# A keys-by-values product laid out in four column quarters, with the row copy written by VectorE

## The chip, the cores and the metric

The kernel runs on 1 core of one Trainium2 chip. The metric is device time in microseconds (us) of one execution; lower is better. TensorE (PE) multiplies, its weight loads are listed apart (PEld); VectorE is DVE, ScalarE is ACT, GpSimd is POOL, and SyncE (SP) issues transfers.

## What is computed

A gated attention block and a feed-forward block on 16 sequences of 256 tokens with 128 features, added to the input. Cut to the part around the change:

```python
lin_kv  = einsum('bgnd,bgne->bde', lk, vg) / n      # n = 256, d = 32, e = 256
lin_out = einsum('bgnd,bde->bgne', lq, lin_kv)
out     = gate * (quad_out + lin_out)
```

`lk` are the rotated linear keys, `vg` the values, `lq` the linear queries. `lin_kv` is one 32x256 matrix for each sequence.

## The kernel before

The 4096 tokens are cut into 8 units of 512 (two sequences of 256). The order of the work of each engine is written out by hand, with semaphores between the engines; the loop over units `u` is software-pipelined, so that the stages of unit u+1 lie between those of unit u. PE runs, for each unit: `scores`, `linear_keys`, `transposes(u+1)`, `mix_keys`, `receptance`, `project_qk(u+1)`, `keys_by_values(u)`, `quadratic(u)`, `linear(u)`, `rotary_heads(u+1)`, `project_gate(u+1)`, `mix_values`, `project_output`, `project_values(u+1)`.

The stages that matter here:

- `keys_by_values` (L991 to L999) multiplies the 32 key columns of a token tile with 256 value columns, for two token tiles `t` and two sequences `b`. Each product is made twice, for two of the four 32-row bands of the PSUM bank `p_kv`, so that the matrix of a sequence stands on 64 partitions as two equal copies. Each fp32 product appears as two records in the trace.
- `high_kv` (ACT, L771 to L777) evicts each sequence's 64 partitions, scaled by 1/256, into `kvs[0:64]` in the fp32r type: rows 0 to 31 are the high part and rows 32 to 63 the copy.
- `low_kv` (DVE, L513 to L519) writes the low part, which is PSUM times 1/256 minus the high part, into `kvs[64:96]`, one instruction for each sequence.
- `linear` (PE, L1008 to L1017) multiplies the 96 rows of `kvs` with 96 rows of queries `lqs` (high, low, copied high), and accumulates on the quadratic part. It waits for `kv_ready`, and so does `rotary_heads` (L926), which reuses the bank.
- `quadratic` (PE, L1001 to L1006) stands on PE between `keys_by_values` and `linear` and needs nothing of `kvs`.

ACT's order is `keys_relu` (L763), `sigmoid` (L769), `silu_qk(u+1)` (L690), `high_kv`, `normalize(u+2)` (L676), `output_bias` (L798), then `move_heads(u+1)` (L704), which waits for `rotary_heads`. DVE's order is `output(u-1)` (L554), `low_kv`, `gate` (L527), which waits for `linear`, `flip_ratios`, `mix` (L497, L502), `feed_forward`. POOL's order is `rstd3s` (L374), `residuals` (L353), `rstds(u+2)` (L296), `shifts`, `half_ratios`, `rotary_inputs(u+1)` (L333, writes `Z`), `steps(u+1)` (L326, writes `step`), `ratios` (L319), `squares` (L360, writes `kact`), `low_queries(u+1)` (L344), `rests` (L367). SP's and ACT's transfers are not touched.

Of the kernel before, what the change touches and what calls it, by code (L numbers as in the profile page):

```python
# [5 lines left out]
ALU = mybir.AluOpType  # L6
ACT = mybir.ActivationFunctionType
AXIS = mybir.AxisListType
F32 = mybir.dt.float32
# [3 lines left out]
P = 128  # L13
SEQ = 256
D = 128
QK = 32
E = 256
EC = E // P
# [3 lines left out]
NB = UNIT // SEQ  # L22
# [3 lines left out]
BLOCK = 32  # L26
HT = NT // 2
MAX_REL = 32
WARM = 13
EPS = 1e-5  # L30

# [14 lines left out]
def block_kernel(nc, x, weights, vectors, rows, consts, out):  # L46
# [8 lines left out]
    with ExitStack() as ctx:  # L55
        def sb(name, shape, dt=F32):
            return ctx.enter_context(nc.sbuf_tensor(name, shape, dt))

        def sem(name):
            return ctx.enter_context(nc.semaphore(name))  # L60
# [59 lines left out]
        lk = sb("lk", [P, NT, QK])  # L120
        v = sb("v", [P, NT, E])
# [3 lines left out]
        kvs = sb("kvs", [3 * QK, NB, E], F32R)  # L125
# [66 lines left out]
        kv_done, kvh_ready, kv_ready = sem("kv_done"), sem("kvh_ready"), sem("kv_ready")  # L192
# [229 lines left out]
        def _(dve):  # L422
# [89 lines left out]

            def low_kv(u):  # L513
                for b in range(NB):
                    dve.wait_ge(kvh_ready, NB * u + b + 1)
                    dve.scalar_tensor_tensor(out=kvs[2 * QK:3 * QK, b, :],  # L516
                                             in0=p_kv[2 * b * QK:(2 * b + 1) * QK, 0:E],
                                             scalar=1.0 / SEQ, in1=kvs[0:QK, b, :].bitcast(F32),
                                             op0=ALU.mult, op1=ALU.subtract).then_inc(kv_ready, 1)  # L519

            def gate(u):
                dve.wait_ge(g_ready, EC * (u + 1))
# [92 lines left out]
            for u in range(units):  # L615
                if u == 0:
                    linear_keys(0)
                    low_part(1)
                    variances(2)
                    rescale(1)  # L620
                    output_means()
                    low_kv(0)
                else:
                    if u + 2 < units:
                        stats(u + 2)
                        variances(u + 2)
                    out_norm(u - 1)
                    linear_keys(u)
                    if u + 1 < units:
                        low_part(u + 1)  # L630
                        rescale(u + 1)
                    output(u - 1)
                    low_kv(u)
                if u + 1 < units:
                    gate(u)
                    if u + 2 < units:
                        flip_ratios(u + 2)
                    mix(u + 1)
                    feed_forward(u)

            u = final
# [3 lines left out]
            for b in range(NB):  # L645
                at = slice(b * SEQ, (b + 1) * SEQ)
# [24 lines left out]
        def _(act):  # L671
# [99 lines left out]
            def high_kv(u):  # L771
                act.wait_ge(kv_done, u + 1)
                if u:
                    act.wait_ge(att_done, EC * u)
                for b in range(NB):
                    act.activation(kvs[0:2 * QK, b, :], p_kv[2 * b * QK:2 * (b + 1) * QK, 0:E],  # L776
                                   ACT.Identity, scale=1.0 / SEQ).then_inc(kvh_ready, 1)  # L777

            def centre_output():

# [46 lines left out]
            for u in range(units):  # L827
                silu_values(u)
                if u == 0:
                    copy_queries(0)  # L830
                scores_relu(u)
                if u + 1 < units:
                    high_part(u + 1)
                scores_square(u)
                keys_relu(u)
                sigmoid(u)
                if u + 1 < units:
                    silu_qk(u + 1)
                high_kv(u)
                if u == 0:  # L840
                    centre_output()
                if u + 2 < units:
                    normalize(u + 2)
                output_bias(u, [p_o] if u < final else p_last)
                if u + 1 < units:
                    move_heads(u + 1)
                    silu_gate(u + 1)
                    value_biases(u + 1)
# [14 lines left out]
        def _(pe):  # L863
# [3 lines left out]
            def warm_up():  # L867

                pe.wait_ge(idle_ready, 1)
                for i in range(WARM):  # L870
                    pe.matmul(ps[:, (0, 1, 6)[i % 3], :], idle[:],  # L871
# [53 lines left out]

            def rotary_heads(n):  # L926
                if n:
                    pe.wait_ge(kv_ready, NB * n)
                else:
                    pe.wait_ge(heads_built, 4)  # L930
                    pe.wait_ge(rope_loaded, 16)
                    pe.wait_ge(row_ready, 1)
                pe.wait_ge(Z_ready, n + 1)
                pe.matmul(p_heads, heads[:], Z[:].rearrange("p b n -> p (b n)"), start=True, stop=True  # L934
                          ).then_inc(heads_done, 1)
# [55 lines left out]
            def keys_by_values(u):  # L991
                pe.wait_ge(v_ready, 2 * (u + 1))
                pe.wait_ge(lk_ready, u + 1)
                for t in range(2):
                    for b in range(NB):
                        for r in (2 * b, 2 * b + 1):
                            last = pe.matmul(p_kv[r * QK:(r + 1) * QK, 0:E], lk[:, 2 * b + t, :],  # L997
                                             v[:, 2 * b + t, :], start=(t == 0), stop=(t == 1))
                last.then_inc(kv_done, 1)  # L999

            def quadratic(u):  # L1001
# [6 lines left out]
            def linear(u):  # L1008
                pe.wait_ge(lq_ready, u + 1)
                pe.wait_ge(lq_copied, 16 * (u + 1))  # L1010
                pe.wait_ge(kv_ready, NB * (u + 1))
                for c in range(EC):
                    for b in range(NB):
                        last = pe.matmul(p_att[:, c, b * SEQ:(b + 1) * SEQ], kvs[:, b, c * P:(c + 1) * P],  # L1014
                                         lqs[:, b * SEQ:(b + 1) * SEQ], start=False, stop=True,
                                         skip_group_check=True)
                    last.then_inc(att_done, 1)  # L1017
# [27 lines left out]
            project_qk(0)  # L1045
            project_gate(0)
            rotary_heads(0)
            transposes_mixed()
            project_values(0)

            for u in range(units):
                scores(u)
                linear_keys(u)
                if u + 1 < units:
                    transposes(u + 1)
                mix_keys(u)
                receptance(u)
                if u + 1 < units:
                    project_qk(u + 1)
                keys_by_values(u)  # L1060
                quadratic(u)
                linear(u)
                if u + 1 < units:
                    rotary_heads(u + 1)
                    project_gate(u + 1)
                mix_values(u)
                project_output(u, [p_o] if u < final else p_last)
                if u + 1 < units:
                    project_values(u + 1)
# [57 lines left out]
```

## Time and profile before

| what | us |
|---|---|
| median of 3 runs (lowest to highest) | 128.41 (128.25 to 128.83) |
| the profiled execution, its own time | 129.74 |
| its span, first to last instruction | 127.1 |
| PE busy | 119.8 (94%) |
| ACT, DVE, POOL busy | 94.5, 90.7, 83.4 |

The mean granted TensorE clock of the span is 0.992 of full speed. Busy shares are averages over the whole span; which wait ends a stage is read from the timeline and the chain of waits. In a chain, a line on an engine counts from the end of the piece before it; in a timeline, consecutive instructions of one line are merged, with their count behind an x, and the time in brackets is the idle time of the engine ahead of them with what ended it.

### The profile page before, as it was taken

The page shows a single profiled execution, that of the slowest core. Times are in us where ns is not written, and L with a number is a line of the kernel's source. Part 1 is how long each engine was busy: PE and PEld are TensorE (multiplying, and loading weights), DVE is VectorE, ACT ScalarE, POOL GpSimd, SP SyncE. Part 2 cuts the span into 40 slices and gives each one's busy share as a digit, 9 for nine tenths or more (in the row PEclk, how much of TensorE's full clock was granted, in tenths as well). Part 3 has the DMA queues.
Part 4 walks back from the last instruction along what each step waited for, and adds up shares of the span by engine and source line. Part 5 has one row for each costly group of instructions (what it writes and reads, how often), then busy time and mean ns, then how long its engine had stood idle before and what let it go on. Part 6 is the DMA issues. An engine that isn't in the chain of part 4 may idle for free.

```text
span 127.1 us, 3007 instructions
## 1 busy us (share of the span) xinstructions
PE 119.8 (94%) x963; PEld 94.7 (75%) x963; DVE 90.7 (71%) x301; ACT 94.5 (74%) x194; POOL 83.4 (66%) x101
## 2 busy tenths in 40 slices
PE   6979999999999999999999999999999999999950
PEld 2445777788689978797679868997779767986940
DVE  0677997799757974887667875797485666478573
ACT  1638798996889788877889598978887783877240
POOL 5456349964995499476976499449948736665061
PEclk9999999999999999999999999999999999999996
DMA  4964320024021602033202502030204011100202
GB/s 113 286 128 160 95 103 8 0 71 139 5 85 30 166 11 88 14 95 101 60 27 53 154 8 83 21 103 0 83 10 104 19 41 41 46 0 0 85 0 85
DMA packets 12545, 8.64 MB, mean 68 GB/s; under 512 B 2193, under 2 KB 10898, under 8 KB 12530
## 3 DMA queue, kind: packets, MB, share of 16 engines
q1 hardware_dynamic: 10672, 6.80, 18.3%
q10 hardware_dynamic: 1858, 1.66, 5.2%
q8 instruction: 7, 0.11, 0.4%
q14 instruction: 8, 0.07, 0.2%
HBM read 5.36 MB, written 2.11 MB: 59 GB/s over the span
## 4 chain that ended last, share of the span: by engine, by line
PE 82%; ACT 10%; issue 4%; DVE 2%; ACTq 0%; POOL 0%; DVEq 0%; POOLq 0%
PE ps L1005 11%; PE ps L1035 9%; PE ps L997 6%; PE ps L977 6%; PE ps L987 6%; PE ps L934 5%; PE ps L871 4%; PE ps L902 4%; PE ps L909 4%; PE ps L1024 4%; PE ps L906 3%; PE ps L962 3%; PE ps L907 3%; PE ps L944 3%; PE ps L1014 3%
## 5 line engine op out<-in xcount | busy, mean ns | idle before, releaser
L344 POOL TENSOR_TENSOR lqs<-qb,lqs 32x512 fp32r<-32x512 f32 x8 | 10.3, 1293 | 13.4 <-ACT lqs L711 10.5
L1005 PEld LDWEIGHTS ps<-a,v 128*128 128x128 f32 x128 | 14.9, 191 | 3.3 <-issue 3.3
L1005 PE MATMUL ps<-a,v 128*128 128x128 f32 x128 | 16.4, 281 | 0.0
L1035 PE MATMUL ps<-wo,gated 128*128 128x128 f32 x128 | 15.7, 276 | 0.1
L1035 PEld LDWEIGHTS ps<-wo,gated 128*128 128x128 f32 x128 | 14.9, 192 | 0.3 <-issue 0.3
L374 POOL TENSOR_TENSOR rstd<-var,mhalf 128x4 f32<-128x4 f32 x7 | 7.1, 1018 | 10.6 <-DVE var L548 10.6
L527 DVE TENSOR_TENSOR gated<-ps,g 128x512 f32<-128x512 f32 x14 | 9.0, 686 | 7.1 <-PE ps L1014 7.1
L367 POOL TENSOR_TENSOR rest<-ffn,xb 128x512 f32<-128x512 f32 x8 | 10.2, 1280 | 5.4 <-DVE ffn L535 4.8
L906 PE MATMUL ps<-xhi,whi 128*128 128x512 f32 x24 | 12.9, 538 | 0.7 <-issue 0.7
L741 ACT ACTIVATE v<-ps 128x512 f32<-128x512 f32 x16 | 9.4, 594 | 5.1 <-PE ps L946 4.4
L296 POOL TENSOR_TENSOR rstd<-var,mhalf 128x8 f32<-128x8 f32 x7 | 11.6, 1655 | 1.8 <-DVE var L442 1.5
L723 ACT ACTIVATE g<-ps,pbias 128x512 f32<-128x512 f32 x16 | 10.8, 676 | 0.9 <-issue 0.5
L516 DVE SCALAR_TENSOR_TENSOR kvs<-ps,kvs 32x256 fp32r<-32x256 f32 x16 | 6.7, 419 | 6.7 <-ACT kvs L776 6.5
L987 PEld LDWEIGHTS ps<-w,xr 128*128 128x128 f32 x64 | 8.4, 191 | 3.8 <-issue 3.7
L554 DVE SCALAR_TENSOR_TENSOR Y<-o,rstd,rest 128x128 f32<-128x128 f32 x32 | 10.7, 395 | 0.0
L333 POOL TENSOR_TENSOR Z<-s,cst 64x512 f32<-64x512 f32 x7 | 8.8, 1263 | 2.4 <-ACT s L690 2.4
L353 POOL TENSOR_TENSOR xb<-X,row 128x512 f32<-128x512 f32 x8 | 10.2, 1273 | 0.0
L944 PE MATMUL ps<-whi,xhi 128*128 128x256 f32 x32 | 9.7, 302 | 0.2 <-ACT ps L732 0.2
L676 ACT ACTIVATE xa<-X,shift,rstd 128x128 f32<-128x128 f32 x24 | 9.8, 483 | 0.0
L909 PE MATMUL ps<-xlo,whi 128*128 128x512 f32 x24 | 9.6, 399 | 0.0
L326 POOL TENSOR_TENSOR step<-xnT 128x512 f32<-128x512 f32 x8 | 8.3, 1032 | 2.0 <-DVE xnT L469 2.0
L907 PE MATMUL ps<-xhi,wlo 128*128 128x512 f32 x24 | 9.4, 392 | 0.0
(108 smaller groups left out, 314.7 us busy)
## 6 DMA issues: line engine op xcount, KB each, us to landing
X<-in_x SPq DMA_DIRECT2D x7, 256.0 KB, 4.5
Q<-ratio_rows SPq DMA_DIRECT2D x7, 256.0 KB, 3.4
out_y<-Y SPq DMA_DIRECT2D x7, 256.0 KB, 2.2
lqs<-lqs ACTq DMA_DIRECT2D x8, 64.0 KB, 2.0
ratio_rows<-qT SPq DMA_DIRECT2D x28, 0.5 KB
kb<-kl ACTq DMA_DIRECT2D x7, 64.0 KB, 2.0
w<-in_weights SPq DMA_DIRECT2D x1, 320.0 KB, 9.8
w<-in_weights SPq DMA_DIRECT2D x1, 288.0 KB, 3.4
```

Of the source, the lines that this page charges most:

```text
L296: pool.tensor_tensor(rstd[n % 2][:], var[n % 2][:], mhalf[:], ALU.pow).then_inc(rstd_ready, 1)
L344: pool.tensor_tensor(lqs[QK:2 * QK, :], qb[0:QK, :], lqs[0:QK, :].bitcast(F32), ALU.subtract).then_inc(lq_ready, 1)
L353: pool.tensor_tensor(xb[:], X[u % NX][:], ln2b.unsqueeze(1).to_broadcast([P, NT, D]), ALU.add).then_inc(xb_ready, 1)
L554: dve.scalar_tensor_tensor(out=Y[u % 2][:, t, :], in0=o1[:, t, :], scalar=rstd3[:, t:t + 1], in1=rest[:, t * D:(t + 1) * D], op0=ALU.mult, ...
L723: act.activation(g[n % 2][:, c, :], p_g[:, c, :], ACT.Silu, bias=pbias[:, c:c + 1]).then_inc(g_ready, 1)
L906: pe.matmul(dst, whi[:, at:at + P], xhi[:], start=True, stop=False)
L907: pe.matmul(dst, wlo[:, at:at + P], xhi[:], start=False, stop=False)
L909: return pe.matmul(dst, whi[:, at:at + P], xlo[:], start=False, stop=True)
L944: pe.matmul(dst, xhi[:, at], whi[:, wv], start=False, stop=False, skip_group_check=True)
L987: last = pe.matmul(p_r[:, tile(t)], xr[:].rearrange("p b n -> p (b n)")[:, tile(t)], w[:, W_R:W_R + D], start=True, stop=True)
L1005: pe.matmul(p_att[:, c, tile(t)], v[:, t, c * P:(c + 1) * P], a2[:, t, :], start=(t == 0), stop=False, skip_group_check=True)
L1035: last = pe.matmul(bank[:, tile(t)], gated[:, c, tile(t)], wo[:, c, :], start=False, stop=(c == EC - 1), skip_group_check=True)
```

## The change

The 4 bands of the PSUM bank now hold the four pairs of sequence `b` and feature half `c`, each 32 rows by 128 columns, each computed once. ACT evicts four pieces of 32x128 into `kvs[0:32]`; DVE computes four low parts of 32x128 into `kvs[64:96]`, and then copies `kvs[0:32]` as a whole (32 x 512) to `kvs[32:64]`. `linear` and `rotary_heads` wait for five signals for each unit in place of two.

```diff
+KV = NB * EC + 1
             def low_kv(u):
                 for b in range(NB):
-                    dve.wait_ge(kvh_ready, NB * u + b + 1)
-                    dve.scalar_tensor_tensor(out=kvs[2 * QK:3 * QK, b, :],
-                                             in0=p_kv[2 * b * QK:(2 * b + 1) * QK, 0:E],
-                                             scalar=1.0 / SEQ, in1=kvs[0:QK, b, :].bitcast(F32),
-                                             op0=ALU.mult, op1=ALU.subtract).then_inc(kv_ready, 1)
+                    for c in range(EC):
+                        at = slice((EC * b + c) * QK, (EC * b + c + 1) * QK)
+                        wide = slice(c * P, (c + 1) * P)
+                        dve.wait_ge(kvh_ready, EC * (NB * u + b) + c + 1)
+                        dve.scalar_tensor_tensor(out=kvs[2 * QK:3 * QK, b, wide], in0=p_kv[at, 0:P],
+                                                 scalar=1.0 / SEQ, in1=kvs[0:QK, b, wide].bitcast(F32),
+                                                 op0=ALU.mult, op1=ALU.subtract).then_inc(kv_ready, 1)
+                dve.tensor_copy(kvs[QK:2 * QK, :, :], kvs[0:QK, :, :]).then_inc(kv_ready, 1)
             def high_kv(u):
                 for b in range(NB):
-                    act.activation(kvs[0:2 * QK, b, :], p_kv[2 * b * QK:2 * (b + 1) * QK, 0:E],
-                                   ACT.Identity, scale=1.0 / SEQ).then_inc(kvh_ready, 1)
+                    for c in range(EC):
+                        at = slice((EC * b + c) * QK, (EC * b + c + 1) * QK)
+                        act.activation(kvs[0:QK, b, c * P:(c + 1) * P], p_kv[at, 0:P], ACT.Identity,
+                                       scale=1.0 / SEQ).then_inc(kvh_ready, 1)
             def rotary_heads(n):
-                    pe.wait_ge(kv_ready, NB * n)
+                    pe.wait_ge(kv_ready, KV * n)
             def keys_by_values(u):
                 for t in range(2):
                     for b in range(NB):
-                        for r in (2 * b, 2 * b + 1):
-                            last = pe.matmul(p_kv[r * QK:(r + 1) * QK, 0:E], lk[:, 2 * b + t, :],
-                                             v[:, 2 * b + t, :], start=(t == 0), stop=(t == 1))
+                        for c in range(EC):
+                            last = pe.matmul(p_kv[(EC * b + c) * QK:(EC * b + c + 1) * QK, 0:P],
+                                             lk[:, 2 * b + t, :], v[:, 2 * b + t, c * P:(c + 1) * P],
+                                             start=(t == 0), stop=(t == 1))
             def linear(u):
-                pe.wait_ge(kv_ready, NB * (u + 1))
+                pe.wait_ge(kv_ready, KV * (u + 1))
```

## Rows read from the trace of the kernel before

**Rows 1.** The page: busy time of each engine, and the chain by engine.

```profile
PE 119.8 (94%) x963; PEld 94.7 (75%) x963; DVE 90.7 (71%) x301; ACT 94.5 (74%) x194; POOL 83.4 (66%) x101
...
PE 82%; ACT 10%; issue 4%; DVE 2%; ACTq 0%; POOL 0%; DVEq 0%; POOLq 0%
```

**Rows 2.** The chain that ended last, unit 3: start us, us, what.

```profile
53.36 0.89 PE ps L1024 x8
...
61.47 1.00 PE ps L997 x16
62.47 1.98 PE ps L1005 x16
64.46 0.48 PE ps L1014 x4
64.94 0.86 PE ps L934 x2
```

**Rows 3.** L997 alone in four stretches of unit 3: length, PE busy, PEld busy, clock.

```profile
61.39:61.60 0.21, 0.20 (x4) 0.16 (x8) 1.00 0.00 0
61.60:61.82 0.22, 0.22 (x8) 0.13 (x4) 1.00 0.39 74
...
62.03:62.25 0.22, 0.22 (x10) 0.00 (x0) 1.00 0.00 0
```

**Rows 4.** The timeline of unit 3 on ACT, DVE and PEld: start us, us, what.

```profile
61.53 0.68 ACT L690 ACTIVATE s<-ps,pbias 64x512 f32<-64x512 f32 x1
...
62.54 0.78 ACT L776 ACTIVATE kvs<-ps 64x256 fp32r<-64x256 f32 x2 [0.33 <-PE ps L997]
63.23 1.64 ACT L676 ACTIVATE xa<-X,shift,rstd 128x128 f32<-128x128 f32 x4
...
60.89 1.13 DVE L554 SCALAR_TENSOR_TENSOR Y<-o,rstd,rest 128x128 f32<-128x128 f32 x4
62.95 0.87 DVE L516 SCALAR_TENSOR_TENSOR kvs<-ps,kvs 32x256 fp32r<-32x256 f32 x2 [0.93 <-ACT kvs L776]
...
64.18 0.54 PEld L1014 LDWEIGHTS ps<-lqs,kvs 96*128 96x128 f32 x4
```

**Rows 5.** Single lines over the span: duration ns min/median/max, first and last start.

```profile
L776 ACT ACTIVATE kvs<-ps x16: 377/378/380, 20.6 to 117.4; 64x256 fp32r<-64x256 f32 x16
...
L516 DVE SCALAR_TENSOR_TENSOR kvs<-ps,kvs x16: 415/419/422, 21.0 to 117.9; 32x256 fp32r<-32x256 f32 x16
...
L857 ACT ACTIVATE squared<-ps x4: 277/277/277, 121.6 to 122.9; 128x128 f32<-128x128 f32 x4
...
L510 DVE COPY lk<-ps x8: 280/281/293, 17.3 to 114.0; 128x128 f32<-128x128 f32 x8
...
L469 DVE COPY xnT<-ps x1: 679/679/679, 14.2 to 14.2; 128x512 f32<-128x512 f32 x1
...
L440 DVE TENSOR_SCALAR var<-mv x8: 171/262/686, 4.5 to 83.9; 128x4 f32<-128x4 f32 x8
...
L497 DVE SCALAR_TENSOR_TENSOR xk<-step,vec,xnT x8: 711/716/1985, 16.0 to 107.5; 128x512 f32<-128x512 f32 x8
```

**Rows 6.** The timeline around 120.4 us, from the chain: DVE's signal to PE.

```profile
119.54 0.77 DVE gated L648 x2
120.31 0.14 issue
120.44 1.58 PE ps L1035 x12
```

**Rows 7.** The timeline of POOL in units 0, 3 and 6, with L1014 of units 0 and 6.

```profile
21.01 1.26 POOL L333 TENSOR_TENSOR Z<-s,cst 64x512 f32<-64x512 f32 x1
22.24 1.03 POOL L326 TENSOR_TENSOR step<-xnT 128x512 f32<-128x512 f32 x1
...
22.28 0.54 PEld L1014 LDWEIGHTS ps<-lqs,kvs 96*128 96x128 f32 x4
...
62.50 1.27 POOL L333 TENSOR_TENSOR Z<-s,cst 64x512 f32<-64x512 f32 x1
63.73 1.03 POOL L326 TENSOR_TENSOR step<-xnT 128x512 f32<-128x512 f32 x1
...
104.96 1.03 POOL L326 TENSOR_TENSOR step<-xnT 128x512 f32<-128x512 f32 x1
105.96 1.03 POOL L360 TENSOR_TENSOR kact<-kr 128x512 f32<-128x512 f32 x1
...
105.62 0.54 PEld L1014 LDWEIGHTS ps<-lqs,kvs 96*128 96x128 f32 x4
```

**Rows 8.** The timeline of DVE and POOL from 24 to 30 us.

```profile
24.23 1.99 DVE L497 SCALAR_TENSOR_TENSOR xk<-step,vec,xnT 128x512 f32<-128x512 f32 x1
...
28.71 0.69 DVE L440 TENSOR_SCALAR var<-mv 128x4 f32<-128x4 f32 x1
...
24.38 1.28 POOL L353 TENSOR_TENSOR xb<-X,row 128x512 f32<-128x512 f32 x1
...
28.08 1.28 POOL L367 TENSOR_TENSOR rest<-ffn,xb 128x512 f32<-128x512 f32 x1
```

**Rows 9.** The timeline of POOL behind unit 3.

```profile
67.73 1.27 POOL L344 TENSOR_TENSOR lqs<-qb,lqs 32x512 fp32r<-32x512 f32 x1 [1.82 <-ACT lqs L711]
```

## The prediction

> **What bounds the kernel now.** I read the busy times and the chain by engine first, then the chain in order of time through one unit (unit 3, counted from 0; units 1 to 6 repeat it), then the timelines of ACT, DVE and POOL there. PE is busy for 94% of the span and makes up 82% of the chain [rows 1]; in unit 3 the chain is PE from end to end, with `keys_by_values`, `quadratic`, `linear` and `rotary_heads` directly behind one another [rows 2]. So time taken out of PE's product is a gain as long as `linear` finds its operand ready. That operand goes PE, ACT, DVE, PE beside `quadratic`'s 1.98 us, and the timeline shows how tight this is: the first eviction starts at T = 62.54, DVE's second low part ends at 62.95 + 0.87 = 63.82, and `linear`'s first weight load is at 64.18 = T + 1.64 [rows 4]. Less the 0.14 us from a DVE end to PE's start [rows 6], 0.22 us is left.
>
> **PE: a gain of 0.42 us.** The product runs in four rounds of 0.215 us (61.39 to 62.25), four 32-column groups at a time [rows 3]. A round now streams 128 columns in place of 256; L1024 streams 128 in 0.89 / 8 = 0.11 us [rows 2]. Four rounds are 0.44 in place of 0.86, so the product ends 0.42 us earlier, and PE would reach `linear` at 64.18 - 0.42 = 63.76. The most that the change can bring is therefore 8 x 0.42 = 3.4 us.
>
> **ACT: four evictions for two.** Eviction can start at T - 0.42 = 62.12. ACT's L690 in front ends at 61.53 + 0.68 = 62.21, and starts may overlap the end before by about 0.10 (L676: four of 0.48 in 1.64), so 62.12 just fits [rows 4]; if not, up to 0.09 is lost. A 128-column eviction takes 0.28 (L857) [rows 5]. The two of today, of 0.378 each, fill 0.78, so they don't overlap but stand 0.02 apart [rows 4, 5]; the new ones read from a new 32-row band each time in the same way, so I take steps of 0.30: ends at 0.28, 0.58, 0.88 and 1.18 behind 62.12. That is 63.30, where the second ends today at 63.32, so `normalize` and what follows on ACT come no later.
>
> **DVE: four low parts for two.** A 256-column one takes 0.419; the slope between L510 and L469 is (679 - 281) / 384 = 1.04 ns a column, so 128 columns take 0.419 - 0.133 = 0.286 [rows 5]. Today's pair fills 0.87, a step of 0.45, 0.03 over the duration [rows 4]: again no overlap, so steps of 0.32. First start 0.31 behind 62.12, the fourth at 1.26, its end at 1.55; ACT's evictions are each done before DVE asks for them.
>
> **DVE: the copy, new.** It starts 1.58 behind 62.12, at 63.70. It reads and writes SBUF, 512 elements on 32 partitions, which no row shows. Bounds for it running alone: 0.28 (L510, a quarter of the elements) and 0.68 (L469, the same count, out of PSUM) [rows 5]. I take 0.41, a start-up as L510's with 256 steps, because of what L440 shows next. PE then starts `linear` at 63.70 + 0.41 + 0.14 = 64.25, against 64.18 today: the cover is used up and the PE gain is gone, +0.07 a unit.
>
> **The copy meets POOL.** This decides. L440 has one SBUF input and an SBUF output of 4 elements; it takes 0.17 at its shortest and 0.69 at 28.71, where it ends at 29.40, 0.04 behind the end (29.36) of POOL's L367, which was running when it came. L497, with two SBUF inputs, takes 0.71 undisturbed and 1.99 at 24.23: it ends at 26.22, 0.56 behind the end of POOL's L353 (25.66) [rows 5, 8]. L516, with one input in PSUM and one in SBUF, never changes (415 to 422 ns in 16), though POOL runs beside it [rows 5, 7]. So a DVE operation with a single SBUF input and SBUF output waits like one with two inputs, that is, it takes a second path to SBUF which POOL uses. The copy is of L440's kind. When it starts, at 63.70, POOL's L333 is ending (63.77) and L326 begins at 63.73, to 64.76 [rows 7]. L497 started 0.15 ahead of L353 and still lost to it [rows 8], so I let the copy lose to L326. What is left of it when POOL ends lies between 0.04 (L440) and 0.56 (L497, 512 elements one by one). An operation that takes two paths for one input can move its elements as two halves, so I take half of L497's: 0.28. The Trainium skill, "VectorE: DVE Perf Modes", section on mode 2x_2P, says that such an fp32 copy reads one tensor through both read ports, two elements a cycle; by it the remainder is an estimated 0.28, and by L497's whole 0.56 the forecast below would be 136.1.
>
> **The sum.** In unit 3 `linear` starts at 64.76 + 0.28 + 0.14 = 65.18, +1.00 against 64.18. POOL's chain hangs, through ACT and `rotary_heads`, on the same PE event as the product does, so the meeting repeats although units get longer. Units 2 to 5 have the same offsets to within 0.05: 4 x 1.00. In unit 0 the copy would start at 22.28 - 1.64 + 1.16 = 21.80, inside L333 (to 22.27) [rows 7]; waiting there ahead of L326, it takes the path between them: 22.27 + 0.42 = 22.69, +0.41; unit 1 likewise, +0.41. In unit 6 it would start at 105.14 inside L326 (to 105.99) [rows 7]: 106.41, +0.79. In unit 7 POOL is idle: +0.07. Sum 0.82 + 4.00 + 0.79 + 0.07 = 5.7 us. The profiled execution is 129.74, with 2.64 outside its span, and lies 1.33 above the median; the sum is made within its span and moves to the median unchanged: 128.41 + 5.7 = **134.1**.
>
> What is queued behind: on DVE the copy delays `gate`, which waits for `linear` anyway. On PE everything behind `linear` waits with it. POOL's operations held off by a copy lose at most 0.28, and POOL stands idle for 1.82 us ahead of L344 [rows 9]. SP's queue and all transfers are untouched. The extra signals, and `rotary_heads`' longer wait (it stands behind `linear`), cost nothing of their own.
>
> **The rivals.**
>
> B. The copy doesn't get in between two POOL operations that stand back to back: units 0 and 1 wait for L326 too (23.27 + 0.42 - 22.28 = +1.41 each), unit 6 for L360 (106.99 + 0.42 - 105.62 = +1.79): 2.82 + 4.00 + 1.79 + 0.07 = 8.7, 137.1. For it: L497 lost at such a joint [rows 8]; against: it may have asked too late. The Trainium skill's "SBUF — State Buffer", section "SBUF: two separate sides", has it that whichever operation starts first holds the shared ports for its whole length; by that B has no room in units 0 and 1.
>
> C. No meeting, since the copy moves one element at a time through one path: 0.68, `linear` at 63.70 + 0.68 + 0.14 = 64.52, +0.34 x 8 = 2.7: 131.1. For it: no copy within SBUF stands in the trace, and fp32r may be treated apart. Against: L440.
>
> D. The copy takes the second path ahead of POOL: +0.07 x 8 = 0.6, 129.0, no change. In units 2 to 5 its start and L326's are within 0.05, so 0.1 to 0.2 of error in my chain decides; units that fall either way give times between D and the forecast.
>
> E. Faster. The starts of the four evictions and low parts overlap, as those of L676 (0.10) and L554 (four of about 0.35 in 1.13, 0.09) do [rows 4]: steps of 0.18 on ACT and 0.20 on DVE, low parts from 0.31, copy at 1.15 behind 62.12 = 63.27, `linear` at 63.82, a gain of 0.36 x 8 = 2.9: 125.5. It decides if the steps fall under 0.24, and only where the copy doesn't wait for L333 as well, which runs until 63.77. Against: both pairs of today stand apart [rows 4].
>
> **How the numbers follow.** Forecast 0.47, B 0.13, C 0.17, D 0.15, E 0.08. Faster by over 0.5% (0.64 us, about what a measurement of this kernel can tell from no change) is E: 0.08; within it is D: 0.15; slower the rest: 0.77. The range runs from just under D to just over B, 128.5 to 137.3; it leaves out E and some spill at both ends, and takes in the 0.56 remainder and the 0.09 on ACT.
>
> **What would show it.** Right: L997's four rounds take 0.44 us; four evictions with steps of 0.30; four low parts of 0.29; a copy whose duration is over 1 us in units 2 to 6 and which ends about 0.28 behind a POOL operation's end, with PE idle about 1.4 us ahead of L1014. In unit 7 the copy takes 0.41. The granted clock stays at 1.00 in units 1 to 6. Wrong: copies that all take 0.4 or 0.7 whatever POOL does (D, C), steps under 0.24 (E), copies that outlast two POOL operations (B), or a clock that falls in the new gaps, which would add to any case.

## The result: slower by 4.3%, and the profile after

The changed kernel takes 134.2 us (median of 4 runs, 133.88 to 136.53) against 128.62 (4 runs, 128.25 to 128.85): a ratio of 1.043, 95% interval 1.039 to 1.047. The one at 136.53 was slow as a whole, at a granted clock of 0.983, and the ratio leaves it out. The profiled execution is 134.30 us with a span of 132.4, against 127.1, at a mean granted clock of 0.993.

The page after, busy times and the chain by engine, to be held against [rows 1]:

```profile
PE 117.4 (89%) x963; PEld 94.8 (72%) x963; DVE 101.5 (77%) x325; ACT 96.3 (73%) x210; POOL 85.2 (64%) x101
...
PE 42%; DVE 20%; ACT 14%; DMA 8%; issue 8%; SPq 3%; POOL 3%; DVEq 0%; ACTq 0%; POOLq 0%
```

PE no longer fills the chain: it has fallen from 82% to 42%, and DVE stands in it with 20%. The chain in order of time through unit 3 (start us, us, what) shows where:

```profile
63.95 0.18 ACT kvs L782
...
64.16 0.28 DVE kvs L520
...
65.11 0.30 DVE kvs L520
65.40 0.03 issue
65.43 1.30 DVE kvs L523
66.73 0.14 issue
66.87 0.71 PE ps L1022 x4
```

In [rows 2] this stretch was PE's alone. Now four low parts (L520, two of them left out above) and the copy (L523, recorded as a cast) stand in the chain, and the copy alone is 1.30 us of it. The timeline of the same unit on ACT, DVE, POOL and PEld, beside [rows 4, 7]:

```profile
63.27 0.68 ACT L694 ACTIVATE s<-ps,pbias 64x512 f32<-64x512 f32 x1
63.86 1.15 ACT L782 ACTIVATE kvs<-ps 32x128 fp32r<-32x128 f32 x4
...
64.16 1.25 DVE L520 SCALAR_TENSOR_TENSOR kvs<-ps,kvs 32x128 fp32r<-32x128 f32 x4 [0.39 <-ACT kvs L782]
65.43 1.29 DVE L523 CAST kvs<-kvs 32x512 fp32r<-32x512 f32 x1
...
64.18 1.26 POOL L334 TENSOR_TENSOR Z<-s,cst 64x512 f32<-64x512 f32 x1
65.41 1.03 POOL L327 TENSOR_TENSOR step<-xnT 128x512 f32<-128x512 f32 x1
...
63.72 1.86 PEld L1013 LDWEIGHTS ps<-a,v 128*128 128x128 f32 x16 [0.20 <-issue]
66.84 0.53 PEld L1022 LDWEIGHTS ps<-lqs,kvs 96*128 96x128 f32 x4 [1.26 <-issue]
```

POOL's L327 began 0.02 ahead of the copy and ended at 66.44; the copy ended at 66.72, 0.28 later. PE's weight loads stood idle for 1.26 us ahead of `linear`. The lines over the whole span (duration ns min/median/max) tell that it is the copy, not the pieces, that varies; beside [rows 5]:

```profile
L782 ACT ACTIVATE kvs<-ps x32: 259/268/272, 20.4 to 122.4; 32x128 fp32r<-32x128 f32 x32
...
L520 DVE SCALAR_TENSOR_TENSOR kvs<-ps,kvs x32: 282/287/296, 20.7 to 123.2; 32x128 fp32r<-32x128 f32 x32
...
L523 DVE CAST kvs<-kvs x8: 416/1206/1298, 22.0 to 123.5; 32x512 fp32r<-32x512 f32 x8
```

The product did become shorter. Its four rounds in unit 3 (length, PE busy, PEld busy, clock), beside [rows 3]:

```profile
63.14:63.28 0.14, 0.13 (x4) 0.14 (x8) 1.00 0.55 117
63.28:63.39 0.11, 0.11 (x9) 0.11 (x8) 1.00 0.00 0
...
63.50:63.61 0.11, 0.11 (x12) 0.02 (x4) 1.00 0.00 0
```

The growth lies for the most part where the sum put it. `linear`'s first weight load, unit by unit, gives how far the changed kernel has fallen behind, and the difference from unit to unit what each unit lost:

| unit | before, us | after, us | behind | lost in this unit | predicted |
|---|---|---|---|---|---|
| 0 | 22.28 | 22.84 | 0.56 | 0.56 | 0.41 |
| 1 | 36.56 | 37.36 | 0.80 | 0.25 | 0.41 |
| 2 | 50.37 | 52.11 | 1.74 | 0.94 | 1.00 |
| 3 | 64.18 | 66.84 | 2.65 | 0.92 | 1.00 |
| 4 | 78.00 | 81.58 | 3.58 | 0.93 | 1.00 |
| 5 | 91.81 | 96.29 | 4.48 | 0.90 | 1.00 |
| 6 | 105.62 | 110.88 | 5.26 | 0.78 | 0.79 |
| 7 | 118.66 | 124.01 | 5.36 | 0.09 | 0.07 |

### The profile page after: what moved, and what is told of

Same layout as the page of the kernel before. It is cut to its first block, busy times and chain, and to the rows that moved or that the text cites. A ratio compares the mean times of both kernels' runs of the same rounds, so it can differ in the third digit from the quotient of the medians.

```text
span 132.4 us, 3047 instructions
## 1 busy us (share of the span) xinstructions
PE 117.4 (89%) x963; PEld 94.8 (72%) x963; DVE 101.5 (77%) x325; ACT 96.3 (73%) x210; POOL 85.2 (64%) x101
## 3 DMA queue, kind: packets, MB, share of 16 engines
q10 hardware_dynamic: 1858, 1.66, 5.0%
HBM read 5.36 MB, written 2.11 MB: 56 GB/s over the span
## 4 chain that ended last, share of the span: by engine, by line
PE 42%; DVE 20%; ACT 14%; DMA 8%; issue 8%; SPq 3%; POOL 3%; DVEq 0%; ACTq 0%; POOLq 0%
PE ps L1043 10%; DMA X<-in_x 8%; DVE kvs L520 7%; DVE kvs L523 6%; PE ps L940 5%; PE ps L1022 4%; PE ps L1032 4%; ACT a L761 4%; ACT s L694 3%; PE ps L968 3%; DVE Y L558 3%; PE ps L908 3%; ACT rt L773 3%; PE ps L952 2%; PE ps L950 2%
## 5 line engine op out<-in xcount | busy, mean ns | idle before, releaser
L1022 PE MATMUL ps<-lqs,kvs 96*128 96x256 f32 x32 | 5.7, 299 | 7.3 <-DVE kvs L523 7.3
L520 DVE SCALAR_TENSOR_TENSOR kvs<-ps,kvs 32x128 fp32r<-32x128 f32 x32 | 9.2, 288 | 3.1 <-ACT kvs L782 2.2
L708 ACT ACTIVATE kl<-ps 64x512 f32<-64x512 f32 x7 | 4.2, 594 | 9.9 <-PE ps L940 9.9
L558 DVE SCALAR_TENSOR_TENSOR Y<-o,rstd,rest 128x128 f32<-128x128 f32 x32 | 10.9, 400 | 0.1
L1022 PEld LDWEIGHTS ps<-lqs,kvs 96*128 96x128 f32 x32 | 4.3, 188 | 8.6 <-issue 8.6
L334 POOL TENSOR_TENSOR Z<-s,cst 64x512 f32<-64x512 f32 x7 | 8.8, 1263 | 2.4 <-ACT s L694 2.4
L354 POOL TENSOR_TENSOR xb<-X,row 128x512 f32<-128x512 f32 x8 | 10.2, 1274 | 0.0
L430 DVE BATCH_NORM_STATS2 st<-X 128x6 f32<-128x128 f32 x32 | 6.9, 279 | 4.0 <-DMA X<-in_x 4.0
L327 POOL TENSOR_TENSOR step<-xnT 128x512 f32<-128x512 f32 x8 | 8.6, 1078 | 2.0 <-DVE xnT L470 2.0
```

The lines of the kernel that those rows point to most:

```text
L354: pool.tensor_tensor(xb[:], X[u % NX][:], ln2b.unsqueeze(1).to_broadcast([P, NT, D]), ALU.add).then_inc(xb_ready, 1)
L520: dve.scalar_tensor_tensor(out=kvs[2 * QK:3 * QK, b, wide], in0=p_kv[at, 0:P], scalar=1.0 / SEQ, in1=kvs[0:QK, b, wide].bitcast(F32), op0= ...
L558: dve.scalar_tensor_tensor(out=Y[u % 2][:, t, :], in0=o1[:, t, :], scalar=rstd3[:, t:t + 1], in1=rest[:, t * D:(t + 1) * D], op0=ALU.mult, ...
```

## The experiments

The theory: PE's product, the evictions and the low parts together are a gain; DVE's copy takes a second path to SBUF that POOL also uses, and waits for a POOL operation; that wait is the whole loss. The rivals put the cost on the four pieces, or on the copy itself, or on any copy within SBUF. Ratios are to the kernel before, run on the same chip in the same sitting. Single executions of the kernel before lay between 128.1 and 131.8 us in these sittings, so the distances between units, read from each profile, are the sharper measure.

**Without the copy** (e1b_no_copy).

```diff
-                dve.tensor_copy(kvs[QK:2 * QK, :, :], kvs[0:QK, :, :]).then_inc(kv_ready, 1)
+            dve.memset(kvs[QK:2 * QK, :, :].bitcast(F32), 0.0)
```

Expected: 

> The changed kernel without DVE's copy: rows 32 to 63 of kvs are set to zero once at the start and stay so, which leaves the product of the high keys-by-values part with the low part of the queries out of the result. Theory (the copy and its meeting with POOL are the whole loss): the fourth low part ends 1.55 us behind the first eviction, linear's first weight load comes at about 1.67 behind it, against 1.64 at which PE is ready, so nearly the whole PE gain shows: 8 x 0.39 = 3.1 us below before, a ratio of about 0.976. Rival (the four small evictions and low parts cost as much): the time stays at or over that of before.

Measured: ratio 0.978 (0.971 to 0.985). `linear` comes 1.66 us behind the first eviction and units 2 to 6 are 13.41 us apart, against 13.81 before. Unit 3 on DVE and PEld:

```profile
62.99 1.25 DVE L520 SCALAR_TENSOR_TENSOR kvs<-ps,kvs 32x128 fp32r<-32x128 f32 x4 [0.38 <-ACT kvs L782]
...
64.35 0.53 PEld L1022 LDWEIGHTS ps<-lqs,kvs 96*128 96x128 f32 x4
```

No idle time stands ahead of L1022. The four evictions and low parts just fit under `quadratic` (the last ends at 64.24); what turns the change from a gain of 2.2% into a loss of 4.3% is the copy.

**POOL's `step` behind the copy** (e2_step_after_copy).

```diff
             def steps(n):
                 pool.wait_ge(xnT_ready, n + 1)
                 if n:
+                    pool.wait_ge(kv_ready, KV * n)
                     pool.wait_ge(mix_ready, 2 * n)
```

Expected: 

> The changed kernel, with POOL's step of the next unit (L326 of before) made to wait until DVE's copy has ended. Theory (the copy loses the second SBUF path to this operation): in units 2 to 6 the copy starts about when POOL's Z ends and takes 0.42 to 0.45 us in place of 1.14 to 1.30, linear comes about 2.13 behind the first eviction in place of 2.83 to 2.99; units 0 and 1 still wait for Z. Sum about 1.1 us over before, 129.7 us. Rival (the copy is slow by itself or for another reason than this POOL operation): its duration stays over 1.1 us, 134 us or more.

Measured: ratio 1.011 (1.002 to 1.019), 130.5 us, a span of 128.7. The copy over the span, then DVE and POOL in unit 3:

```profile
L524 DVE CAST kvs<-kvs x8: 417/417/1121, 22.4 to 119.7; 32x512 fp32r<-32x512 f32 x8
...
65.03 0.42 DVE L524 CAST kvs<-kvs 32x512 fp32r<-32x512 f32 x1
...
65.58 1.04 POOL L328 TENSOR_TENSOR step<-xnT 128x512 f32<-128x512 f32 x1 [0.55 <-issue]
```

The same copy takes 0.417 in units 2 to 7 once L328 is out of its way; only in units 0 and 1 (0.72 and 1.12) does it still wait, there for `Z`. `linear` comes 2.11 behind the first eviction, and units 2 to 6 are 13.86 apart: 0.05 more than before each, which is the change without the meeting, rival D's +0.07. So the loss has two parts: a copy that waits for nothing takes the gain back (from 13.41 to 13.86), and the meeting with L327 adds the rest (to 14.73).

**The copy alone, on the old product** (e3_copy_alone).

```diff
-                    act.activation(kvs[0:2 * QK, b, :], p_kv[2 * b * QK:2 * (b + 1) * QK, 0:E],
+                    act.activation(kvs[0:QK, b, :], p_kv[2 * b * QK:(2 * b + 1) * QK, 0:E],
...
+                dve.tensor_copy(kvs[QK:2 * QK, :, :], kvs[0:QK, :, :]).then_inc(kv_ready, 1)
```

Expected: 

> The kernel before with one part of the change alone: PE's product stays as it was (each sequence computed twice, 256 columns), ACT evicts 32 rows of each sequence, DVE makes two low parts and then the copy. Theory (in most units POOL sets when the copy ends, so PE's shorter product is worth nothing in the changed kernel): the copy starts 1.31 us behind the first eviction, in units 2 to 5 inside POOL's step, and linear comes at the end of step plus 0.42, as in the changed kernel: about 134.3 us, the same as the changed kernel. Rival (gain and loss add up, and the changed kernel still has its 3.4 us of PE gain): 137.6 us.

Measured: ratio 1.038 (1.028 to 1.049); the profiled execution 134.16 us with a span of 132.3, against the changed kernel's 134.30 and 132.4. Unit 3 on DVE and POOL:

```profile
64.51 0.87 DVE L517 SCALAR_TENSOR_TENSOR kvs<-ps,kvs 32x256 fp32r<-32x256 f32 x2 [0.92 <-ACT kvs L778]
65.41 1.14 DVE L521 CAST kvs<-kvs 32x512 fp32r<-32x512 f32 x1
...
65.24 1.03 POOL L327 TENSOR_TENSOR step<-xnT 128x512 f32<-128x512 f32 x1
```

Again the copy ends 0.28 behind L327 (66.55 against 66.27), and units 2 to 5 are 14.74 us apart, as in the changed kernel (14.73). The product takes twice as long here and it makes no difference: POOL sets the time at which the copy ends, and in these units PE's shorter product only makes its wait longer.

**ACT copies** (e4_act_copy).

```diff
-                dve.tensor_copy(kvs[QK:2 * QK, :, :], kvs[0:QK, :, :]).then_inc(kv_ready, 1)
...
+                act.wait_ge(kvh_ready, NB * EC * (u + 1))
+                act.activation(kvs[QK:2 * QK, :, :], kvs[0:QK, :, :], ACT.Identity).then_inc(kv_ready, 1)
```

Expected: 

> The changed kernel with the copy moved from DVE to ACT, as a fifth instruction behind the four evictions (32 x 512, SBUF to SBUF). Theory (only an operation on the path that POOL shares waits): ACT's copy has the same duration, about 0.62 us, in every unit whatever POOL does; linear comes about 1.17 + 0.62 + 0.12 = 1.91 behind the first eviction against 2.06 in the terms of before, a gain of 0.15 x 8 = 1.2, about 127.4 us if ACT's later work isn't late, up to 130 if ACT's 0.6 us of extra work makes the value biases late. Rival (any copy within SBUF meets POOL): durations over 1 us in units 2 to 5 and 134 us or more.

Measured: ratio 1.006 (1.001 to 1.011). ACT's copy over the span, and a row of the list of waits (in total, times, longest):

```profile
L784 ACT ACTIVATE kvs<-kvs x8: 628/631/631, 21.2 to 118.8; 32x512 fp32r<-32x512 f32 x8
...
PEld ps L951 <- ACT ps L735: 2.4, 6, 1.3
```

ACT's copy never varies, while POOL runs beside it as before, and `linear` comes 1.92 behind the first eviction. So it isn't every copy within SBUF that waits. But units 2 to 6 are 13.99 apart: PE now waits for the value biases (L735), which stand behind ACT's extra work.

**Value biases first** (e5_act_copy_bias, run again as e5_again, and alone on the kernel before as e8_bias_alone).

```diff
                     move_heads(u + 1)
+                    value_biases(u + 1)
                     silu_gate(u + 1)
-                    value_biases(u + 1)
```

Expected: 

> The kernel of the run with ACT's copy, with one more change of order on ACT: the two value biases of the next unit (which PE's project_values waits for, up to 1.3 us in that run) stand ahead of the two gate activations in place of behind them. Theory (in that run linear already came 1.92 behind the first eviction, a gain of 0.14 a unit, and PE lost 0.33 a unit again to the late biases): PE no longer waits for the biases, units 2 to 6 are 13.67 us apart against 13.81 before, in all 1.1 us or a little more below before, a ratio of 0.985 to 0.992. Rival (ACT's extra 0.6 us makes something else late, such as the gate activations for PE's next transposes): units stay at 13.9 or over and the time at 129 us or more.

> The kernel with ACT's copy and the early biases once more, beside the split copy on the same chip. In its first profile units 2 to 6 were 13.66 us apart as expected, but the first two units were 0.9 us longer than in a run with a granted clock of 1.00 there. Theory (that start is chance of the execution and not the kernel): the ratio comes to between 0.985 and 0.993. Rival (ACT's work in unit 0 delays the start each time): 0.993 or over, and a profile whose units 0 to 2 are again 14.0 us apart or more.

> The kernel before with the value biases ahead of the gate activations on ACT, and nothing else. Theory (the early biases only take away a wait that ACT's copy made; PE hardly waits for them before): units stay 13.81 us apart and the ratio lies between 0.995 and 1.001. Rival (the gain of the runs with ACT's copy is that of the new order): units of 13.67 us or less and a ratio of 0.99 or under.

Measured: 0.996 (0.992 to 1.001) and 0.999 (0.995 to 1.003) with ACT's copy; 0.999 (0.995 to 1.003) for the order alone, whose units stay at 13.82. With ACT's copy units 2 to 6 are 13.66 to 13.68 apart in both profiles, as expected. But the first evictions come at 21.2 and 21.5 us, against 20.6 before, and units 0 to 2 are 14.0 and 14.3 apart both times (14.27 and 13.81 before), so the expected ratio was missed in both runs, and what the rival of the second run foretold came out. The second profile from 10 to 14 us (the last columns are the clock, DMA share and GB/s):

```profile
10.00:12.00 2.00, 1.98 (x5) 1.41 (x6) 1.17 (x7) 1.34 (x3) 0.71 (x1) 0.59 0.30 96
12.00:14.00 2.00, 2.00 (x6) 1.56 (x6) 1.70 (x6) 0.96 (x2) 1.43 (x3) 0.56 0.73 241
```

The clock granted there was 0.59 and 0.56 of full speed, so for most of these 4 us, ahead of unit 0, PE ran at the lower of its two levels (1.2 GHz). It was so in both profiles of this kernel and in that without the copy, whose first eviction comes at 21.4 us, and 1.00 in the eight others, with 20.0 to 20.8; whether the kernel has a part in it was not settled. ACT's copy is not needed for it, as the fall in the kernel without any copy shows.

**The copy split between DVE and ACT** (e7_split_copy), on top of ACT's copy with the early biases; `linear` waits for one more signal.

```diff
             def low_kv(u):
+                dve.wait_ge(kv_done, u + 1)
+                dve.tensor_scalar(kvs[QK:2 * QK, NB - 1, P:E], p_kv[3 * QK:4 * QK, 0:P], 1.0 / SEQ, None,
+                                  ALU.mult).then_inc(kv_ready, 1)
...
+                        if b == NB - 1 and c == EC - 1:
+                            act.wait_ge(kv_ready, KV * u + 1)
...
-                act.activation(kvs[QK:2 * QK, :, :], kvs[0:QK, :, :], ACT.Identity).then_inc(kv_ready, 1)
+                act.activation(kvs[QK:2 * QK, :, :].rearrange("p b e -> p (b e)")[:, 0:3 * P],
+                               kvs[0:QK, :, :].rearrange("p b e -> p (b e)")[:, 0:3 * P], ACT.Identity).then_inc(kv_ready, 1)
...
-                    output(u - 1)
-                    low_kv(u)
+                    if u < final:
+                        output(u - 1)
+                    low_kv(u)
+                    if u == final:
+                        output(u - 1)
```

Expected: 

> The kernel with ACT's copy and the early biases, with the copy split: DVE, which is idle until ACT's first eviction is done, writes the last of the four pieces of the copy itself, scaled out of PSUM, ahead of its low parts; ACT copies the other three (32 x 384). In the last unit DVE's low parts stand ahead of the output of the unit before. Theory (linear waits for ACT's copy, 1.80 behind the first eviction): ACT's copy is 0.11 us shorter, linear comes at 1.84 in place of 1.92, units 2 to 6 are 13.58 us apart in place of 13.66, and the last unit's linear at 1.84 in place of 2.02: 0.7 us below the run before, a ratio to before of about 0.985 to 0.99. Rival (DVE's extra piece pushes the four low parts back): linear stays at 1.92 or later and nothing is gained.

Measured: 127.65 us, ratio 0.991 (0.987 to 0.995), a little short of the expected 0.985 to 0.99, and the only version that computes everything and beats the kernel before. Unit 3 on ACT, DVE and PEld:

```profile
63.52 0.52 ACT L792 ACTIVATE kvs<-kvs 32x384 fp32r<-32x384 f32 x1
...
62.34 0.29 DVE L516 TENSOR_SCALAR kvs<-ps 32x128 fp32r<-32x128 f32 x1
62.66 1.24 DVE L523 SCALAR_TENSOR_TENSOR kvs<-ps,kvs 32x128 fp32r<-32x128 f32 x4
...
64.15 0.54 PEld L1032 LDWEIGHTS ps<-lqs,kvs 96*128 96x128 f32 x4
```

`linear` comes 1.81 behind the first eviction and units 2 to 6 are 13.57 apart, 0.24 less than before. Units 0 to 2 gain nearly nothing (14.19 and 13.86 against 14.27 and 13.81): in unit 1 DVE's first piece starts 0.74 behind the first eviction, since the output of unit 0 stands ahead of it (L560, 33.60 to 35.01), and POOL's `Z` comes later there too: `rotary_heads` of that unit starts 0.77 us behind `linear`, against 0.55 in the changed kernel.

**The copy with a scalar from SBUF** (e6_pointer_copy).

```diff
-                dve.tensor_copy(kvs[QK:2 * QK, :, :], kvs[0:QK, :, :]).then_inc(kv_ready, 1)
+                dve.tensor_scalar(kvs[QK:2 * QK, :, :], kvs[0:QK, :, :].bitcast(F32), one[0:QK, 0:1], None,
+                                  ALU.mult).then_inc(kv_ready, 1)
```

Expected: 

> The changed kernel with DVE's copy written as a multiplication by a column of ones read from SBUF (one scalar per partition) in place of a plain copy; the values are the same. In the trace of before, DVE's normalisation of 128 columns, which reads its scalars in the same way, took 297 to 347 ns even while POOL was running. Theory a (any single-input operation from SBUF to SBUF takes both paths): durations as with the plain copy, over 1.1 us in units 2 to 6, 134 us. Theory b (with a scalar per partition it uses one path alone): one element at a time, 0.68 to 0.75 us in every unit, linear at 2.4 behind the first eviction, 131 us.

Measured: ratio 1.035 (1.027 to 1.043), units 2 to 5 14.75 apart.

```profile
L527 DVE TENSOR_SCALAR kvs<-kvs,one x8: 476/1238/1324, 21.6 to 123.3; 32x512 fp32r<-32x512 f32 x8
```

Theory a holds: with a scalar for each partition DVE takes both paths too, and waits the same.

## Why the prediction came out

**PE.** 0.42 us a unit was predicted from L1024's pace; from the product's first matmul to the first eviction it is 0.71 in place of 1.14, 0.43. e1b shows 0.40 of it arriving in the units' distance.

**The four pieces.** Evictions of 0.28 in steps of 0.30 were predicted, 0.27 in steps of 0.29 measured; low parts of 0.286 in steps of 0.32, 0.28 to 0.30 and 0.31 to 0.32 measured; the copy's start 1.58 behind the first eviction, 1.57 measured. That neither pair overlapped in the kernel before was the row that excluded E.

**The copy's length and its wait.** Undisturbed, 0.41 was predicted from a start-up and half of 512 steps, and 0.416 measured in unit 7; that is under the 0.53 that 512 elements take at the 1.04 ns each of L510 and L469, so more than one moves at a time. The Trainium skill's "VectorE: DVE Perf Modes", section on mode 2x_2P, has an fp32 copy within SBUF move two elements a cycle, one through each of two read ports, and the 0.416 agrees with that. The remainder behind a POOL operation was put at 0.28 and is 0.28. That the copy meets POOL was read from L440, 4 elements long; e2 removes the meeting and the wait is gone, e4 moves the copy to another engine and it is gone too.

**Who goes first.** The forecast had the copy lose to `step` where both start together, and go ahead of it where it was already waiting behind `Z`. Unit 1 shows the second case, on DVE and POOL:

```profile
36.19 1.06 DVE L523 CAST kvs<-kvs 32x512 fp32r<-32x512 f32 x1
...
35.70 1.26 POOL L334 TENSOR_TENSOR Z<-s,cst 64x512 f32<-64x512 f32 x1
36.93 1.22 POOL L327 TENSOR_TENSOR step<-xnT 128x512 f32<-128x512 f32 x1
```

The copy ends at 37.25, 0.29 behind L334, and L327 takes 1.22 in place of its 1.03: it was held off by the copy. So B is out, here as in unit 6. The copy began 0.74 ahead of L327 here, 0.82 ahead of L361 in unit 6, and with the old product 0.28 ahead of L327 in unit 0, and went first each time; L497 began 0.15 ahead of L353 and did not [rows 8]. In units 2 to 5 L327 began 0.01 to 0.05 ahead of the copy. The Trainium skill's "SBUF — State Buffer", section "SBUF: two separate sides", has whichever operation starts first hold the shared ports to its end. The copies agree with that; L497 doesn't, as far as the starts in the record tell when an operation asks for the path.

**Terms that missed.** Seven of the eight terms were off by 0.02 to 0.16, and they partly cancel. Unit 0 lost 0.56 for 0.41: its first eviction came only 0.24 earlier and not 0.42, so the product itself began 0.18 later in this execution than in that of before, ahead of anything that the change touches (in the profiles with a clock of 1.00 the first evictions lie anywhere between 20.0 and 20.8 us). Unit 1 lost 0.25 for 0.41: from `linear` of unit 0 to the first eviction of unit 1 it is 11.77 us in place of 12.63, 0.86 shorter where the product explains 0.43, since PE waited for the value biases in that stretch before (L944, of `project_values`), so that part of the delay fell into idle time. The list of waits of the kernel before has it (in total, times, longest):

```profile
PEld ps L944 <- ACT ps L732: 0.6, 2, 0.4
```

In the changed kernel this wait is gone, and the order alone (e8_bias_alone) also takes 0.46 from the distance of units 0 and 1 and 0.30 from that of units 6 and 7. The sum took a delay of `linear` to pass on whole, and there it didn't. Unit 7's 0.09 agrees with the predicted 0.07 by luck, through two errors: the second of these waits of PE took up 0.31 in the same way, and the low parts came 0.36 late, which the working had not seen:

```profile
119.34 2.84 DVE L558 SCALAR_TENSOR_TENSOR Y<-o,rstd,rest 128x128 f32<-128x128 f32 x4
122.20 1.25 DVE L520 SCALAR_TENSOR_TENSOR kvs<-ps,kvs 32x128 fp32r<-32x128 f32 x4
...
119.18 1.27 POOL L354 TENSOR_TENSOR xb<-X,row 128x512 f32<-128x512 f32 x1
120.73 1.04 POOL L361 TENSOR_TENSOR kact<-kr 128x512 f32<-128x512 f32 x1 [0.28 <-ACT kr L767]
```

POOL was called idle in unit 7; but DVE's output ahead of the low parts (L558, two SBUF inputs) meets L354 and L361, and its four take 2.84 us in place of 1.13 [rows 4]. It did so in the kernel before as well, and ended at 116.96, ahead of the first eviction at 117.02; with the first eviction earlier it no longer was in time. Units 2 to 5 lost 0.90 to 0.94 for 1.00: `step` ended 14.32 to 14.35 us behind the `linear` before it, where the sum took unit 3's 14.39, and `linear` came 0.40 behind it for 0.42. In the profile the whole is 5.4 for 5.7. The medians differ by 5.6; that this is within 0.1 of the forecast is in part luck, since the start of unit 0 alone moved by 0.18.

## What to carry to other kernels

Before moving a copy to an engine with free time, ask by which way it reaches its data and who else is on it: a DVE operation from SBUF to SBUF waited for whole POOL operations on 512 elements here, one with an input in PSUM never did, and ACT's copy of the same rows was longer alone (0.63 against 0.42) but the same every time. Look for a short operation of the same kind in the trace of before whose maximum is far over its minimum; a 4-element one showed here that the copy would wait. And where an engine gives back time ahead of a hand-over, compare the chain that feeds the hand-over first: 0.22 us were left under `quadratic`, and what goes beyond comes off the gain one for one. The distance of units 2 to 5 is 13.81 - 0.43, plus what `linear` comes later than 1.64 behind the first eviction, in each version with the shorter product but the one where PE waits for the value biases: at 1.66 (no copy) that is 13.40, and 13.41 was measured; at 1.81 (the split copy) 13.55 and 13.57; at 2.11 (`step` behind the copy) 13.85 and 13.86; at 2.98 (the changed kernel) 14.72 and 14.73.

## What else the runs showed

- A POOL operation that a DVE copy has overtaken shows it in its own duration: 1.21 and 1.22 for 1.03 (L327, units 0 and 1), so it lost 0.19, within the 0.28 allowed for.
- Not every POOL operation holds a DVE operation up: in the kernel before, L554, with two SBUF inputs, takes 0.34 to 0.35 also beside POOL's L296 (8 elements for each partition, 1.65 us long), and over 1.0 where it waits for L353 or L360 (512 elements).
- A scalar read from SBUF doesn't keep DVE to one path: 0.476 us for 512 elements undisturbed, and over 1.1 beside POOL in units 1 to 6.
- Four ACT evictions that each read the next 32-row band of a PSUM bank don't overlap (steps of 0.29 for 0.27), while ACT's L680 on full tiles still does (four of 0.48 in 1.63).
- The clock granted between 10 and 14 us fell to 0.5 to 0.7 in three of eleven profiles, of two kernels, and stayed at 1.00 in the others.
